# Expert inputs of the last 1,024 tokens: fp32 product against three bf16 products, slots in two banks of 320

### Which function is being tuned?

```python
x = _layernorm(x + attention(x))                       # (1, 2048, 128)
x = x.reshape(G, T, H)                                 # 2 groups of 1024 tokens
gate, idx = jax.lax.top_k(softmax(x @ w_router), 2)
# pos: the token's place in its expert's queue; disp_k: one-hot over C = 80 places
dispatch = disp_k.sum(axis=2)                          # (G, T, E, C), zeros and ones
expert_in = einsum('gtec,gth->egch', dispatch, x)
h = relu(einsum('egch,ehf->egcf', expert_in, wi))
expert_out = einsum('egcf,efh->egch', h, wo)
y = einsum('gtec,egch->gth', combine, expert_out)
```

### What was edited?

The rows of the last 1,024 tokens are written as a sum of three bf16 numbers: ScalarE rounds `x1` to bf16, GpSimd subtracts, ScalarE rounds the rest, GpSimd subtracts again. This is done once for each of the last two query blocks, into space of `qT[0]` that is free by then. The one-hot rows are written as bf16. The dispatch takes the 8 tiles in turn, and for each tile three parts times two halves of 320 slots, with both halves' banks open at once. An expert then waits for the half that holds its slots.

```diff
-        hot = [after[:, i * 2 * SLOTS:(i + 1) * 2 * SLOTS].bitcast(F32) for i in range(MT)]
+        hot = [after[:, i * 2 * SLOTS:i * 2 * SLOTS + SLOTS] for i in range(MT)]
...
+        if s >= SUPERS // MOE_GROUPS * (MOE_GROUPS - 1):
+            out += [(b + 7, "x1_high", s), (b + 8, "x1_middle", s)]
...
+    if g < MOE_GROUPS - 1:
+        return TURN[("in_turn", (g, ((e + 1) * CAP - 1) // QUERIES))]
+    return TURN[("dispatch", (g, e * CAP // HALF_SLOTS))]
...
# GpSimd
+                        nc.gpsimd.tensor_tensor(x1_rest[:, tiles, :], x1[:, arg * QT:(arg + 1) * QT, :], x1_parts[:, 0, tiles, :],
+                                                ALU.subtract).then_inc(x1_rest_made, 1)
...
+                        nc.gpsimd.tensor_tensor(x1_parts[:, 2, tiles, :], x1_rest[:, tiles, :], x1_parts[:, 1, tiles, :],
+                                                ALU.subtract).then_inc(x1_low, 1)
...
# ScalarE
+                        act.wait_ge(x1_done, arg + 1)
+                        nc.scalar.activation(x1_parts[:, 0, tiles, :], x1[:, arg * QT:(arg + 1) * QT, :], ACT.Copy).then_inc(x1_high, 1)
...
+                        act.wait_ge(x1_rest_made, k + 1)
+                        nc.scalar.activation(x1_parts[:, 1, tiles, :], x1_rest[:, tiles, :], ACT.Copy).then_inc(x1_middle, 1)
...
-                        lo = arg[1] * QUERIES
-                        n = min(QUERIES, SLOTS - lo)
+                        lo, n = arg[1] * HALF_SLOTS, HALF_SLOTS
                         nc.scalar.activation(einT[:, lo:lo + n], turn_bank((name, arg))[:, 0:n], ACT.Copy).then_inc(empty["scalar"], 1)
...
# TensorE
+            def dispatch(g):
+                for half in range(2):
+                    take_bank(pe, ("dispatch", (g, half)))
+                pe.wait_ge(x1_high, SUPERS // MOE_GROUPS)
+                for i in range(MT):
+                    pe.wait_ge(hots_made, i + 1)
+                    for part in range(PARTS):
...
+                        for half in range(2):
+                            ins = nc.tensor.matmul(turn_bank(("dispatch", (g, half)))[:, 0:HALF_SLOTS], x1_parts[:, part, i, :],
+                                                   hot[i][:, half * HALF_SLOTS:(half + 1) * HALF_SLOTS],
+                                                   start=(i == 0 and part == 0), stop=(i == MT - 1 and part == PARTS - 1), skip_group_check=True)
...
-                    for i in range(MT):
-                        pe.wait_ge(hots_made, i + 1)
-                        ins = nc.tensor.matmul(bank[:, 0:n], x1[:, g * MT + i, :], hot[i][:, part * QUERIES:part * QUERIES + n],
-                                               start=(i == 0), stop=(i == MT - 1))
```

More of the change, by code:

```diff
@@ L62 @@
 ST = SLOTS // P
+HALF_SLOTS = SLOTS // 2
 PIECE = 2
@@ L259, in inputs_from @@
 def inputs_from(g, e):
-    name = "in_turn" if g < MOE_GROUPS - 1 else "dispatch"
-    return TURN[(name, (g, ((e + 1) * CAP - 1) // QUERIES))]
+    if g < MOE_GROUPS - 1:
+        return TURN[("in_turn", (g, ((e + 1) * CAP - 1) // QUERIES))]
+    return TURN[("dispatch", (g, e * CAP // HALF_SLOTS))]
 def norm_count(key):
@@ L319, in program @@
         blended = after[:, blended_from:blended_from + 2 * BT * C].bitcast(F32).rearrange("p (n c) -> p n c", c=C)
+        free_q = qT[0][:, :, :].rearrange("p h t -> p (h t)")
+        x1_parts = free_q[:, 0:PARTS * MT * C].rearrange("p (a n c) -> p a n c", a=PARTS, n=MT)
+        x1_rest = free_q[:, PARTS * MT * C:(PARTS + 2) * MT * C].bitcast(F32).rearrange("p (n c) -> p n c", n=MT)
         router = sb("router", [C, EXPERTS])
@@ L443, in program @@
         shifts = sem("shifts")
+        x1_high = sem("x1_high")
+        x1_rest_made = sem("x1_rest_made")
+        x1_middle = sem("x1_middle")
+        x1_low = sem("x1_low")
         dist_made = sem("dist_made")
@@ L662, in _ @@
                         nc.gpsimd.tensor_tensor(res[:, :, :], res[:, :, :], x[:, k * QT:(k + 1) * QT, :], ALU.add).then_inc(summed, 1)
+                    if name == "x1_high":
+                        k = arg - SUPERS // MOE_GROUPS * (MOE_GROUPS - 1)
+                        tiles = slice(k * QT, (k + 1) * QT)
+                        pool.wait_ge(x1_high, k + 1)
+                        nc.gpsimd.tensor_tensor(x1_rest[:, tiles, :], x1[:, arg * QT:(arg + 1) * QT, :], x1_parts[:, 0, tiles, :],
+                                                ALU.subtract).then_inc(x1_rest_made, 1)
+                    if name == "x1_middle":
+                        k = arg - SUPERS // MOE_GROUPS * (MOE_GROUPS - 1)
+                        tiles = slice(k * QT, (k + 1) * QT)
+                        pool.wait_ge(x1_middle, k + 1)
+                        nc.gpsimd.tensor_tensor(x1_parts[:, 2, tiles, :], x1_rest[:, tiles, :], x1_parts[:, 1, tiles, :],
+                                                ALU.subtract).then_inc(x1_low, 1)
                     if name == "one_hot":
@@ L1214, in keep_busy @@
                     nc.tensor.matmul(acc[:, :], ident[:, :], causal[:, :], start=True, stop=True, skip_group_check=True)
+            def dispatch(g):
[5 more added lines that the diff above has]
+                    for part in range(PARTS):
+                        if i == 0 and part == 1:
+                            pe.wait_ge(x1_middle, SUPERS // MOE_GROUPS)
+                        if i == 0 and part == 2:
+                            pe.wait_ge(x1_low, SUPERS // MOE_GROUPS)
+                        for half in range(2):
+                            ins = nc.tensor.matmul(turn_bank(("dispatch", (g, half)))[:, 0:HALF_SLOTS], x1_parts[:, part, i, :],
+                                                   hot[i][:, half * HALF_SLOTS:(half + 1) * HALF_SLOTS],
+                                                   start=(i == 0 and part == 0), stop=(i == MT - 1 and part == PARTS - 1), skip_group_check=True)
+                            if i == MT - 1 and part == PARTS - 1:
+                                ins.then_inc(turn_made, 1)
             def task(name, arg):
                 t = (name, arg)
+                if name == "dispatch":
+                    if arg[1] == 0:
+                        dispatch(arg[0])
+                    return
                 if t == ("x1_turn", SUPERS - 1):
```

### What does the profiler show before the change?

One profiled execution on the slowest core, in us unless ns is written; L12 is line 12 of the kernel. 1 busy time (PEld: TensorE's weight loads), 2 busy tenths in 40 slices (PEclk: granted clock), 3 DMA queues, 4 the chain that ended last, 5 costly groups with the idle time before them and its releaser, 6 DMA issues.

```text
span 567.1 us, 10250 instructions
## 1 busy us (share of the span) xinstructions
PE 515.9 (91%) x3413; PEld 218.6 (39%) x3459; DVE 439.3 (77%) x1299; ACT 351.3 (62%) x727; POOL 63.2 (11%) x64
## 2 busy tenths in 40 slices
PE   4969999989999999899999999999999999979990
PEld 2523343334333334233455443333233232244980
DVE  3799999998988989789777779989889852547525
ACT  0624566666777756577756657667777779934242
POOL 9400000000000000271000045000000000000040
PEclk9968999999999999899999999999999999998995
DMA  3357998100000300011000026000000000000033
GB/s 90 110 165 176 270 245 219 25 1 2 2 1 2 86 2 2 10 53 38 2 2 13 2 42 46 2 2 0 2 2 2 1 2 10 19 11 0 13 40 47
DMA packets 26009, 24.88 MB, mean 44 GB/s; under 512 B 3042, under 2 KB 23268, under 8 KB 25956
## 3 DMA queue, kind: packets, MB, share of 16 engines
q1 hardware_dynamic: 21876, 20.42, 13.6%
q0 software_dynamic: 1280, 2.62, 3.9%
q10 hardware_dynamic: 2800, 1.18, 0.8%
HBM read 16.81 MB, written 7.28 MB: 42 GB/s over the span
## 4 chain that ended last, share of the span: by engine, by line
issue 54%; PE 31%; DVE 8%; ACT 2%; DMA 2%; POOL 2%; SPq 0%; POOLq 0%; ACTq 0%; DVEq 0%
PE acc L1189 9%; PE ring L1152 7%; PE ring L1172 6%; DVE unused L862 3%; PE ms L1152 2%; DVE part_max L857 2%; PE ring L1292 1%; DMA back<-exp_out,slot_out 1%; PE ring L1176 1%; POOL back L652 1%; PE ring L1286 1%; ACT probs L722 1%; DMA wo<-in_L_attn_W_dkv 1%; DVE part_max L862 1%; POOL res L662 1%
## 5 line engine op out<-in xcount | busy, mean ns | idle before, releaser
L722 ACT ACTIVATE probs<-ring 128x512 f32<-128x512 f32 (+3 forms) x560 | 268.2, 536 | 127.5 <-PE ring L1176 68.2
L857 DVE TENSOR_REDUCE part_max<-ring 128x1 f32<-128x512 f32 x302 | 201.2, 686 | 31.5 <-PE ring L1152 29.2
L1172 PE MATMUL ring<-qT,kT 128*128 128x512 bf16 (+3 forms) x594 | 196.8, 347 | 4.8 <-ACT probs L722 4.2
L1152 PE MATMUL ring<-kT,qT 126*128 126x512 bf16 (+3 forms) x489 | 170.0, 360 | 10.0 <-DVE part_max L862 4.6
L1189 PE MATMUL acc<-probs,v 128*9 128x512 f32 (+3 forms) x1280 | 147.7, 533 | 1.8 <-ACT yT L733 0.9
L1152 PEld LDWEIGHTS ring<-kT,qT 126*128 126x128 bf16 x489 | 47.2, 98 | 128.3 <-DVE part_max L857 60.5
L862 DVE CUSTOM_DVE_ANT_0 unused<-ring,causal 128x128 bf16<-128x128 f32 (+3 forms) x187 | 87.4, 483 | 6.3 <-PE ring L1152 5.2
L1172 PEld LDWEIGHTS ring<-qT,kT 128*128 128x128 bf16 x640 | 61.3, 98 | 56.3 <-ACT probs L720 15.7
L857 DVE TENSOR_REDUCE part_max<-ms 128x1 f32<-128x512 f32 x82 | 56.3, 687 | 5.8 <-PE ms L1152 4.9
L1176 PE MATMUL ring<-later,ident 128*128 128x128 bf16 x256 | 54.6, 218 | 0.7 <-issue 0.2
L1152 PE MATMUL ms<-kT,qT 126*128 126x512 bf16 (+3 forms) x151 | 52.2, 346 | 1.7 <-DVE part_max L857 0.8
(11 more groups left out here) (192 smaller groups left out, 369.2 us busy)
## 6 DMA issues: line engine op xcount, KB each, us to landing
kT<-parts_k SPq DMA_DIRECT2D x18, 192.0 KB
qT<-parts_q SPq DMA_DIRECT2D x18, 192.0 KB
wi<-in_L_ffn_wi SPq DMA_DIRECT2D x1, 2048.0 KB, 12.2
parts_k<-wi SPq DMA_DIRECT2D x3, 384.0 KB, 3.7
parts_q<-wi SPq DMA_DIRECT2D x3, 384.0 KB, 4.7
kT<-parts_k SPq DMA_DIRECT2D x12, 96.0 KB
qT<-parts_q SPq DMA_DIRECT2D x12, 96.0 KB
x<-in_L_attn_x ACTq DMA_DIRECT2D x4, 256.0 KB, 4.4
```

The costliest lines, as they stand in the source:

```text
L722: nc.scalar.activation(probs[:, at, 0:width], ring[:, bank, 0:width], ACT.Exp).then_inc(exp_done, 1)
L857: nc.vector.tensor_reduce(dst, BANKS[ITEM_BANK[i]][:, :], AX.X, ALU.max).then_inc(sc_used, 1)
L1152: nc.tensor.matmul(BANKS[ITEM_BANK[i]][:, 0:w], qT[s % 2][0:MROW, head, qt * P:(qt + 1) * P], kT[0:MROW, head, c * QUERIES:c * QUERIES + w ...
L1172: ins = nc.tensor.matmul(bank[:, 0:QUERIES - off], kT[:, head, j * P:(j + 1) * P], qT[s % 2][:, head, off:QUERIES], start=True, stop=True, ...
```

### How long did it take before?

| what | value |
|---|---|
| time of the profiled execution | 568.89 us |
| its span in the trace | 567.1 us |
| TensorE busy over the span | 515.9 us, 91% |
| VectorE, ScalarE, GpSimd busy | 439.3, 351.3, 63.2 us |
| granted TensorE clock, 505 to 511 us | 0.74 |
| 511 to 516 us | 0.63 |
| 516 to 545 us | 1.00 |
| last `x1` rows normalised by VectorE (`L940`) | 508.53 us, 1.12 us long |
| VectorE's last one-hot row with gates (`L1043`) | 530.19 us, 0.89 us long |
| last expert's copy out of PSUM (`L1087`) | 540.88 us, 0.29 us long |
| first gather of expert rows on GpSimd (`L652`) | 543.77 us |
| wait on the last gathered rows ends | 558.73 us |

### What was predicted before the run?

The prediction took the second group's chain after 500 us, overlapped by nothing, as the bound: 1.7 us saved before the first expert, less 0.2 us allowance, leaves 1.5 us, giving 567.7 us, range 566.7 to 569.2 us.

### Faster or slower?

Change in run time: -0.52%.

The kernel after takes 565.51 us (median of 13 runs, 563.41 to 570.55), the kernel before 568.95 us (13 runs, 566.83 to 572.86). The ratio is 0.9948, 95% interval 0.9926 to 0.9971, so the change takes between 1.7 and 4.2 us away. The forecast was faster, by 1.5 us.

The account below looks back on a forecast made before the run.

Parts of the forecast that it names:

- The sum for the dispatch: Last group's dispatch on TensorE: 48 bf16 products of 0.133 us take 6.4 us, ending near 524.5 us, first expert near 525.1 us.
- The split is free: Last block's rounding and subtracting: from near 509.7 to near 513.5 us, well before 518 us; first block's lies in attention.
- The 0.2 us that the sum allowed: Allowance for VectorE's small operations being slowed beside GpSimd's subtractions: 0.2 us off the gain.
- The way to a slower kernel: Before the first expert the clock falls; expert products cost 4 us for 2; with slower subtractions 569.8 us; slower, chance 0.07.
- the new wait before the first expert: Between dispatch and first expert: TensorE waits for ScalarE's copy of the first half, 0.44 us plus some 0.1 us handover.
- the chain's gain: Second group's chain after 500 us: nothing overlaps it, so TensorE's saving before the first expert reaches the end; 1.5 us net.
- the 1.7 us of the dispatch: From one-hot rows to first expert: start moves from 526.81 us to near 525.1 us, shifting everything behind by 1.7 us.
- the term put at nothing: Kernel outside the second group's chain: the prediction counted no gain there.
- The range: Whole kernel's time: 566.7 to 569.2 us around a predicted 567.7 us.

### Why was the prediction right about the dispatch and short in the whole?

**Main cause: TensorE's dispatch, the products of the rows with the one-hot rows, is 1.61 us shorter because its products are bf16.** That is about half of the measured 3.0 us; the other half has no shown cause. From the first dispatch product to the first expert it was 8.73 us and is 7.12 us, 7.11 us in a second trace. With the tile order and the two halves alone, in fp32, it was 8.89 us, so the numbers' type brings the gain and not the order. With every product made twice it was 13.63 us, and the kernel took 572.91 us against 566.04 us for the kernel after when it was timed again: 6.9 us for 6.5 us of added products. By their intervals that difference is good to about 2 us, so what TensorE saves here reaches the end, one for one as far as can be told.

**The sum for the dispatch was right.** It forecast 48 products of 0.133 us and the first expert 7.0 us behind the first product; it was 0.136 us and 7.12 us. The Trainium skill, page "TensorE: Matmul & The Clock Gate", section "Wait — 56ns, not 53.3ns?", gives the distance of two products as columns through 2.4 GHz plus about 2.5 ns. By that 320 columns are an estimated 0.1358 us, and the trace agrees.

**The split is free, as forecast.** With only the rounding and subtracting added to the kernel before, the first expert started 25.98 us after the last copy of `yT` (attention's results) out of PSUM, as it did without (25.99 us). In the kernel after the last subtraction of the chain ended at 511.25 + 1.24 = 512.49 us, 4.6 us ahead of the first product. The 0.2 us that the sum allowed for VectorE's small operations beside GpSimd was not needed: last `yT` copy to first product took 17.26 us before and 17.24 us after.

**The way to a slower kernel, a fall of the granted clock in the new wait before the first expert, did not come.** The clock stayed at 1.00 through that wait, in which TensorE idles for 0.44 us. It is a real danger all the same. In the trace with one part of three multiplied TensorE waits for most one-hot rows; the clock fell to 0.50, and the first experts' 16 passes took 3.67 us instead of 1.98 us. The median of that kernel was no lower than that of after (566.41 against 566.04 us).

**The step that failed: the forecast took the chain's gain for the whole gain, and put the rest of the kernel at nothing.** From the 1.7 us of the dispatch it took 0.2 us, "which leaves 1.5 us", without a term for anything outside this chain. The measured gain is 3.0 us by the ratio (0.9948 of 568.95 us), interval 1.7 to 4.2 us. The chain in the traces explains 1.61 - 0.07 = 1.54 us of it; 0.07 us is what the experts' stage got longer. So the term put at nothing came out at about 1.4 us. The comparison made again gave 0.9947 (0.9926 to 0.9968), a gain of at least 1.8 us, so this is more than the chance of one comparison. It does not look tied to the bf16 products either. By their ratios the split alone was 1.0 us faster than before, with the chain as long as before; the order alone in fp32 was 0.9 us faster, with the dispatch 0.16 us longer; every product twice was 3.9 us slower, where the dispatch and the experts add 5.0 us. Each of these three alone is still within its interval. The kernel before, set against itself, gave 1.0001 (0.9977 to 1.0026): no sign that the way runs are compared makes the difference, though 1.3 us of it would fit into that interval.

**Where the rest comes from is not settled.** One candidate is a fall of the granted clock near 230 us, behind a wait of 2.14 us that all kernels have alike. It costs 1.46 us (37.12 against 35.66 us between two copies of `yT`). It stood in both traces of before and in neither of after, and the first instruction that the change adds runs only at 377.55 us. But it stood in the trace with the split alone, for half of its cost in the one with every product twice, and not in the one with the order alone in fp32. The granted clocks of all runs speak against it: their mean is 0.9704 over 64 runs of the kernel before and 0.9704 over 22 of after, while one such fall takes 0.003 off the mean of a span (0.50 for 2 us, 0.86 and 0.79 for 2 us on either side of that). And the 27 of those 64 runs with 0.972 or more still had a median of 569.1 us. This does not exclude it, as the mean also counts the end of the span, where TensorE has no work. The Trainium skill, page "TensorE: Matmul & The Clock Gate", section "What's actually happening", says that the window in which the chip judges activity runs freely and does not restart with the kernel; by that this fall would be chance and would not favour a kernel, and the equal means agree. Two things were not tried: filling the wait near 230 us with other products in both kernels, and adding to the kernel before nothing but the four semaphores that every changed kernel declares more than it.

**The range was drawn too narrow.** It went from 566.7 to 569.2 us, and the kernel after took 565.51 us. Three runs of before were known, and they lay within 0.9 us; 13 runs lay between 566.83 and 572.86 us. The start alone scatters: the first copy of `yT` stood between 63.22 and 68.67 us in eight traces, with the same instructions ahead of it.

### What carries over to other kernels?

An fp32 product with 0/1 rows can be made of three bf16 parts, and TensorE here needed 48 x 0.136 = 6.5 us where its fp32 passes had needed 8.7 us; that gain reaches the end when the splitting fits into idle time of other engines and the products are the limit of their stage. Check that TensorE stays busy: in the trace where a third of the products made it wait for most rows, the clock fell and took back more than was won. When an expected gain is under 0.5%, take the spread from more than three runs, and cut both traces at common marks before giving the whole difference to the change.

### What did the runs show that was not expected?

- The same wait of 2.14 us, at the same place of the program, was followed by a granted clock of 0.50 in some traces and 1.00 in others, for 1.46 us of difference.
- With one part of three multiplied TensorE made its products in pairs, 0.72 us from pair to pair, with a wait of 0.27 us before each of the last six. Over these 5.81 us it was busy for 3.82 us, and then the clock was 0.50 for the next 3.53 us.
- From the last copy of `yT` to the first dispatch product the mean granted clock was 0.80 both before and after (17.26 and 17.24 us). In one trace, with every product twice, it was 0.89, and the stage took 15.61 us. So a higher clock ahead of the dispatch went with as much time as the change took from the dispatch; no experiment changed that stage.
- GpSimd's subtractions of 128x512 took 1.15 and 1.24 us beside VectorE's small operations, and VectorE's chain was no longer for it (17.24 against 17.26 us).
- The time from the last expert's copy to the end of the wait on the gathers scatters from 16.80 to 18.53 us with the same transfers.
